# The first tile's gate and up products moved into the last three expert slots

## What was changed

The preparation of tile rows begins two slots sooner (`FIRST` 15 to 13), and the scalars and statistics of tiles 1 and 2 go into slots 16 to 18. The transpose of tile 0's rows is issued between those of weight chunks 9 and 10. One pair of tile 0's gate and up products is issued in each of the slots 16, 17 and 18, in PSUM banks 6 and 7, and the fourth after `slot_ht(18)`; `slot_y(18)` follows it. Their silu, hidden product and weighing go into the same slots on ScalarE, VectorE and GpSimd. Tile 0 uses only one pair of banks. The write-only output of the square moves to `w_junk`.

```diff
-        gate_ps, up_ps = [bank[4], bank[5], bank[2]], [bank[6], bank[7], bank[3]]
+        gate_ps, up_ps = [bank[6], bank[4], bank[2]], [bank[7], bank[5], bank[3]]
-        FIRST = NS - 4
+        FIRST = NS - 6
+        WITH_TILE = NS - 3
         def pair(n):
-            return n % 2 if n < 2 * NC else n % RING
+            return 0 if n < NC else n % RING
 # SyncE
             for c in range(3 * WN):
+                if c == 3 * WN - 2:
+                    tile_qxT(0, 0)
                 weights_T(c)
...
-            tile_qxT(0, 0)
 # GpSimd, slot t, behind the rounding of the slot's chunk
-            pool.wait_ge(lnw_in, 16)
+                if t == WITH_TILE:
+                    x_steps(1, 1)
+                    pool.wait_ge(lnw_in, 16)
+                if t == WITH_TILE + 1:
+                    x_scalars(2, 0)
+                if WITH_TILE <= t < NS:
+                    weigh(0, 0, t - WITH_TILE)
+
+            weigh(0, 0, 3)
 # ScalarE, slot t
                 u = t - FIRST - 1
+                if u == 0:
+                    act.wait_ge(w_q, 2 * WN)
                 if u in (0, 1):
                     tile_xc(u, u)
                 if u == 0:
                     tile_xi(0, 0)
                 weight_abs(t)
+                if t == WITH_TILE:
+                    act.wait_ge(b_gu, 1)
+                if t >= WITH_TILE:
+                    silu(0, 0, t - WITH_TILE)
+                if t == WITH_TILE:
+                    tile_xi(1, 1)
+                if t == WITH_TILE + 1:
+                    tile_xc(2, 0)
+                if t == WITH_TILE + 2:
+                    square(0, 0, 0)
                 slot_hh(t)
 # TensorE, slot t, behind slot_xt(t + 2)
+                if t == WITH_TILE:
+                    for i in range(2):
+                        pe.wait_ge(wT_ok[i], 16 * WN)
+                    pe.wait_ge(w_mean, 3)
+                if t >= WITH_TILE:
+                    gate_up(0, 0, t - WITH_TILE)
                 slot_y(t - 1)
             slot_ht(NS - 1)
+            gate_up(0, 0, 3)
+            slot_y(NS - 1)
 # in gate_up
-                    if w == 0 and 2 <= n < 2 * NC:
-                        pe.wait_ge(hb_ok, n - 1)
-                    if w == 0 and n > 2 * NC:
+                    if w == 0 and 1 <= n < NC:
+                        pe.wait_ge(hb_ok, n)
+                    if w == 0 and n == NC:
+                        pe.wait_ge(hl_ok, NS)
+                    if w == 0 and n == NC + 1:
+                        pe.wait_ge(added, NS)
+                    if w == 0 and n > NC + 1:
                         pe.wait_ge(hb_ok, n - RING + 1)
 # VectorE, slot t
+                if t == WITH_TILE + 1:
+                    tile_mean(2, 0)
...
+                if t >= WITH_TILE:
+                    hidden(0, 0, t - WITH_TILE)
+                if t == WITH_TILE:
+                    tile_qx(1, 1)
+                    dve.wait_ge(added, NX + 3)
+                    tile_stats(2, 0)
+                if t == WITH_TILE + 1:
+                    tile_var(2, 0)
+                if t == WITH_TILE + 2:
+                    tile_max(2, 0)
+                    tile_inv(2, 0)
                 slot_hl(t)
-                if u == 0:
-                    dve.wait_ge(added, NX + 2)
-                    dve.wait_ge(w_q, 2 * WN)
+                if u in (0, 1):
+                    dve.wait_ge(added, NX + u + 1)
```

More of the change, by code:

```diff
@@ L178, in routed_experts_then_quantised_ffn @@
         res = [CTf[:, F + i * D:F + (i + 1) * D] for i in range(2)]
-        junk = CTf[:, F + 2 * D:F + 3 * D].bitcast(BF16)
+        junk = w_junk[:, 0:F // 2]
         g_b = [S1[:, 2 * F + (4 + i) * D:2 * F + (5 + i) * D] for i in range(RING)]
@@ L599, in step @@
                     scatter(u - 3, 1 - par)
-            for u in range(NT + 3):
+            for u in range(1, NT + 3):
                 step(u, u % 2)
@@ L726, in square @@
             def square(u, par, half):
-                if u == 0:
-                    act.wait_ge(y_ok, NS)
+                act.wait_ge(w_abs, 3 * WN)
                 act.wait_ge(hb_ok, NC * u + 2 * (half + 1))
@@ L775, in _ @@
                     slot_xn(t + 3)
+            silu(0, 0, 3)
             def step(u, par):
@@ L795, in step @@
                     square(u, par, 0)
-            for u in range(NT + 1):
+            for u in range(1, NT + 1):
                 step(u, u % 2)
@@ L932, in slot_y, with gate_up @@
                 product(y_ps[s % 2], hT[s % 2], off, 1, 0).then_inc(y_ok, 1)
+            def gate_up(u, par, c):
+                if c == 0:
+                    pe.wait_ge(b_qT[par], 8 * (u - par) + 16)
+                n = NC * u + c
+                for w, ps, done in ((0, gate_ps, gate_ok), (1, up_ps, gu_ok)):
+                    if w == 0 and 1 <= n < NC:
[5 more added lines that the diff above has]
+                    if w == 0 and n > NC + 1:
+                        pe.wait_ge(hb_ok, n - RING + 1)
+                    block_w = WT[:, w * up0 + c * WCH:w * up0 + (c + 1) * WCH].rearrange(
+                        "p (c k i) -> p k c i", c=WCH // D, k=KC)
+                    for k in range(KC):
+                        last = nc.tensor.matmul(ps[pair(n)].rearrange("p (c i) -> p c i", i=P), qxT[par][:, k, :],
+                                                block_w[:, k, :, :], start=(k == 0), stop=(k == KC - 1))
+                    last.then_inc(done, 1)
             slot_xt(0)
@@ L1024, in step @@
                         down(u - 2, par, c - 1)
[L1027 to L1033, removed]
             step(1, 1)
@@ L1037, in _ @@
                 pe.wait_ge(wT_ok[i], 16 * 3 * WN // 2)
-            pe.wait_ge(added, NS)
             for u in range(2, NT + 3):
@@ L1492, in step @@
                     hidden(u, par, 2)
-                if u == 0:
-                    slot_add(NS - 1)
                 if live(u + 2):
@@ L1503, in step @@
                     tile_factor(u + 2, par)
-            dve.wait_ge(added, NS - 1)
-            step(0, 0)
+            hidden(0, 0, 3)
+            slot_add(NS - 1)
+            hidden_max(0, 0, 0)
+            tile_factor(2, 0)
             dve.wait_ge(added, NS)
```

## What the kernel has to compute

```python
x = x + _L0_xattn_ref(_layernorm(x), token_ids, ctx, ctx, ctx)   # expert e: y = (silu(x @ W[e].T) * (x @ W[e].T)) @ W[e].T
x = x + _L0_ffn_ref(_layernorm(x), w_gate, w_up, w_down, ln_weight)

# _L0_ffn_ref
h = jax.nn.silu(bit_linear(x, w_gate)) * bit_linear(x, w_up)
h = rms_norm(h, ln_weight)
return bit_linear(h, w_down)
# bit_linear: rows rounded to 8 bits by their own largest value, weights rounded to -1, 0, 1 by the mean of their absolute values
```

## Where the time went without the edit

| | |
|---|---|
| median of 3 runs | 334.93 us (334.66 to 337.38) |
| the profiled execution's own time | 335.37 us |
| its span in the profile | 333.6 us |
| mean granted TensorE clock | 0.994 |
| TensorE matmuls busy | 304.5 us, 91% |
| VectorE busy | 243.4 us, 73% |
| GpSimd busy | 231.5 us, 69% |
| ScalarE busy | 215.8 us, 65% |

### Profiler output for the unedited kernel

One profiled execution on the slowest core, in us unless ns is written; L12 is line 12 of the kernel. 1 busy time (PEld: TensorE's weight loads), 2 busy tenths in 40 slices (PEclk: granted clock), 3 DMA queues, 4 the chain that ended last, 5 costly groups with the idle time before them and its releaser, 6 DMA issues. The chain is left out here.

```text
span 333.6 us, 5619 instructions
## 1 busy us (share of the span) xinstructions
PE 304.5 (91%) x1501; PEld 151.1 (45%) x1502; DVE 243.4 (73%) x559; ACT 215.8 (65%) x303; POOL 231.5 (69%) x297
## 2 busy tenths in 40 slices
PE   1779989999999999969789999999999999999962
PEld 1526645555455555534334444444444444444421
DVE  5787875766874666735887988988989889877630
ACT  3566759767666745414679777788677786776520
POOL 2356655137677678923787799899799997899731
PEclk9989999999999999999999999999999999999999
DMA  6899599006999397740034324444235443354360
GB/s 214 324 305 391 192 310 372 8 0 96 278 211 236 64 119 199 123 83 18 16 64 79 75 67 99 107 90 88 73 88 111 95 81 80 81 110 94 75 149 31
DMA packets 77712, 44.16 MB, mean 132 GB/s; under 512 B 68145, under 2 KB 68145, under 8 KB 77553
## 3 DMA queue, kind: packets, MB, share of 16 engines
q1 hardware_dynamic: 74880, 34.62, 44.1%
q0 software_dynamic: 2800, 9.18, 7.9%
HBM read 22.81 MB, written 4.19 MB: 81 GB/s over the span
## 5 line engine op out<-in xcount | busy, mean ns | idle before, releaser
L989 PE MATMUL psum<-WT,STAGE 128*128 128x512 bf16 x512 | 120.0, 379 | 4.5 <-DMA STAGE<-STAGE 2.6
L529 POOL TENSOR_TENSOR STAGE<-STAGE 128x512 f32<-128x512 f32 x64 | 81.4, 1272 | 24.3 <-DVE STAGE L1379 23.9
L989 PEld LDWEIGHTS psum<-WT,STAGE 128*128 128x128 bf16 x512 | 49.9, 98 | 65.4 <-DVE STAGE L1379 2.9
L1004 PE MATMUL psum<-WT,CT 128*128 128x512 bf16 x256 | 64.6, 379 | 4.2 <-DMA CT<-STAGE 4.2
L1379 DVE SCALAR_TENSOR_TENSOR STAGE<-psum,sx,STAGE 128x512 f32<-128x512 f32 x64 | 47.9, 748 | 17.6 <-PE psum L989 8.5
L724 ACT ACTIVATE STAGE<-psum,sx 128x512 f32<-128x512 f32 x64 | 43.2, 676 | 17.7 <-PE psum L989 17.6
L897 PE MATMUL psum<-CT,xT 128*128 x228 | 53.6, 386 | 0.1
L897 PE MATMUL psum<-CT,hT 128*128 x228 | 52.3, 379 | 0.9 <-issue 0.9
L744 ACT ACTIVATE STAGE<-STAGE,sh 128x2048 int16<-128x2048 f32 (+1 forms) x17 | 32.2, 1901 | 28.3 <-DVE sh L1407 28.3
L1004 PEld LDWEIGHTS psum<-WT,CT 128*128 128x128 bf16 x256 | 24.8, 98 | 35.2 <-DMA CT<-STAGE 5.7
L1386 DVE TENSOR_REDUCE sh<-STAGE 128x1 f32<-128x1024 f32 x32 | 38.6, 1206 | 0.3 <-POOL STAGE L529 0.3
(11 more groups left out here) (157 smaller groups left out, 406.0 us busy)
## 6 DMA issues: line engine op xcount, KB each, us to landing
STAGE<-experts_dram SPq DMA_DIRECT2D x4, 1024.0 KB, 9.6
STAGE<-w_gate_dram SPq DMA_DIRECT2D x8, 512.0 KB, 8.9
STAGE<-w_up_dram SPq DMA_DIRECT2D x8, 512.0 KB, 8.0
STAGE<-w_down_dram SPq DMA_DIRECT2D x8, 512.0 KB, 5.0
STAGE<-ln_weight_dram SPq DMA_DIRECT2D x1, 1024.0 KB, 5.4
CT<-STAGE SPq DMA_TRANSPOSE x17, 4.3
X<-x_dram,idx POOLq DMA_INDIRECT x16, 6.5
STAGE<-STAGE SPq DMA_TRANSPOSE x16, 2.4
```

Of the source, the lines that this page charges most:

```text
L529: nc.gpsimd.tensor_tensor(hw[par][:, c * D:(c + 1) * D], h[:, c * D:(c + 1) * D], lnw[:, c * D:(c + 1) * D], ALU.mult).then_inc(hw_ok, 1)
L989: last = nc.tensor.matmul(ps[pair(n)].rearrange("p (c i) -> p c i", i=P), qxT[par][:, k, :], block_w[:, k, :, :], start=(k == 0), stop=(k ...
L1004: last = nc.tensor.matmul(d_ps[par].rearrange("p (c i) -> p c i", i=P), qT[par][:, k, :], rows_w[:, k, :, :], start=(k == 0), stop=(k == F ...
```

## A guess before measuring

The kernel was taken as bound by TensorE's back-to-back matmuls. Idle time of 1.8 plus 8.5 us, with 0.5 to 1 us left, made 11 us against 5.8, about 5 us more: 339.8 us, range 336.5 to 343.0.

## Measured

Run time went up by 2.5%.

The changed kernel took 344.82 us (median of 4 runs, 342.72 to 346.43) against 335.24 us (median of 4, 334.66 to 337.38): ratio 1.0252, 95% interval 1.0195 to 1.0309. It is slower. The profiled execution took 343.61 us with a span of 341.9 us and a mean granted clock of 0.982; before it was 335.37, 333.6 and 0.994.

What follows compares the result with a forecast made beforehand.

Steps and rivals of the forecast that it cites:

- The most that could be gained, 5.8 us: TensorE's idle time in four places near the change, 5.8 us, the most removable since no matmul is taken away.
- the four holes behind them: TensorE idle 2.62 us before the first gate and up product, then 0.59, 1.31 and 1.27 us up to tile 0's down product.
- the sum: TensorE idle time of 1.8 plus 8.5 us, and 0.5 to 1 us left: 11 us against 5.8, about 5 us more.
- A gate and up pair was put at 3.5 us: In each of three slots, 3.5 us of a gate and up pair would fill no TensorE hole.
- The old holes of 0.59 and 1.31 us: Two of TensorE's four idle places before the change, placed by the prediction before tile 2's products.
- The two new waits: TensorE idle 1.8 us in slot 14 for ScalarE's late rows, and 8.5 us more in the forecast idle time.
- 6.7 us: TensorE's wait from 132.1 us until the first pair starts at 138.8 us at best, behind chunk 9's transpose.
- Its 1.3 us for the tile scalars on GpSimd: GpSimd gets the scalars of tiles 0 and 1 ahead of chunk 9, about 1.3 us, an estimate.
- I leave 0.5 to 1 us of the old bubbles: Before the first down product, 0.5 to 1 us of TensorE's old idle time was expected to remain.

## Looking back

### Why the prediction was wrong in its size and right in its direction

**Slower was forecast, and it is slower, but by about 9.6 us and not 5: 344.82 us lies outside the range of 336.5 to 343.0 us.** The main cause was the one forecast. The DMA transpose of tile 0's rows was issued behind that of weight chunk 9, and TensorE stood 7.63 us before the first gate and up pair. With that transpose issued ahead of chunk 9's alone, and nothing else altered, the kernel took 334.27 us: the whole loss was gone. The kernel with that transpose in the earlier place is level with the kernel before (335.24 us), so the rest of the change brought no clear gain either.

**The most that could be gained, 5.8 us, was not contradicted.** TensorE had no hole in slots 16 to 18 that the moved pairs could fill, so only the four holes behind them were to be had. Two readings on the way were wrong, and neither entered the sum. A gate and up pair was put at 3.5 us; its eight matmuls take 1.89 us, and the next group starts 1.73 us after they start. The old holes of 0.59 and 1.31 us were put before tile 2's products; by the count of matmuls (eight to a pair) they stood before tile 1's third and fourth pair.

**The two new waits held, each a little too large.** For slot 14, where ScalarE waits for the factor of tile 0, 1.8 us was forecast and 1.38 us came (1.14 + 0.24). For the first pair, which waits for the two queued transposes, 8.5 us was forecast and 7.63 us came. The forecast began with 6.7 us, worked out from the times of the kernel before, and added for a later chunk 9. Its 1.3 us for the tile scalars on GpSimd was right (131.28 to 132.61 us). Chunk 9 was ready 2.8 us later than before, but TensorE also reached the pair 1.7 us later (its transposes ahead of the pair start at 133.35 us, not 131.66), and 6.7 + 2.8 - 1.7 us is 7.8 us. The wait could be computed because the path from the end of a weight chunk's rounding to the first pair took 5.0 us before and after. In the old place the path took as long, but TensorE came to the pair at 146.5 us, and in the new one at 134.0 us.

**The step that failed first: "I leave 0.5 to 1 us of the old bubbles".** 2.92 us stood there (1.07 + 0.55 + 1.30), and only the last is an old hole. The old holes of 0.59 and 1.31 us before tile 1's pairs closed. New ones came: 1.07 us before tile 0's fourth pair, which has to wait for the third hidden product because tile 0 has a single pair of banks, and 0.55 us before tile 2's first pair, which waits for the transpose of its rows. Giving tile 0's products a sooner place did not free its chain, because it is held by VectorE's order. Its third hidden product stood behind the sum of slot 17, and its two largest-value reductions behind the sum of slot 18 and behind tile 1's first product. VectorE's timeline of the changed kernel (L1242 a slot's sum, L1409 a hidden product, L1416 a reduction):

```profile
162.51 0.75 DVE L1242 SCALAR_TENSOR_TENSOR X<-psum,mask,X 128x512 f32<-128x512 f32 x1 [2.19 <-PE psum L921]
163.18 0.74 DVE L1409 SCALAR_TENSOR_TENSOR STAGE<-psum,sx,STAGE 128x512 f32<-128x512 f32 x1
...
168.50 0.75 DVE L1242 SCALAR_TENSOR_TENSOR X<-psum,mask,X 128x512 f32<-128x512 f32 x1 [1.77 <-PE psum L921]
169.17 1.21 DVE L1416 TENSOR_REDUCE sh<-STAGE 128x1 f32<-128x1024 f32 x1
...
170.49 0.75 DVE L1409 SCALAR_TENSOR_TENSOR STAGE<-psum,sx,STAGE 128x512 f32<-128x512 f32 x1
...
171.76 1.21 DVE L1416 TENSOR_REDUCE sh<-STAGE 128x1 f32<-128x1024 f32 x1
```

VectorE idles 2.19 and 1.77 us before the two sums with tile 0's work behind them. With the early transpose and these operations reordered, two of the three holes closed (1.07 and 0.54 us) and 1.32 us stayed; why that one stays no run shows.

**The second step: the sum had no term for the clock.** It counted 11 us of idle time and took every matmul at full speed. Idle time was 11.93 us, but behind the 7.63 us hole the first pair ran at a granted clock of 0.50, which is 1.2 GHz: 3.57 us in place of 1.89, 1.68 us more. Filling that hole with 32 matmuls whose result is thrown away left the wait as it was, brought the pair to 1.90 us, and the kernel took 340.84 us instead of 344.82. Of the remaining 2.3 us of that difference the profiled executions show 0.8 us arising before slot 14, ahead of the filled hole, and 0.6 us in a shorter hole before the last down product; the rest is not settled. The changed kernel's four executions range over 3.7 us with mean granted clocks of 0.975 to 0.986, where the four with the filled hole have 0.990 to 0.999.

**The sum put right** for the profiled executions: 6.14 us more idle time and 1.68 us of lower clock are 7.8 us of the 8.3 us by which the span grew. The median grew 1.3 us more than that. The two slowest of the four executions have the two lowest clocks, but only one was profiled, so where they lost it is open.

**The sooner preparation by itself** is a small part. With that alone put into the kernel before, it took 337.40 us, ratio 1.0065; its 1.3 us in slot 14 were regained by a shorter hole before the first pair. Of its profiled execution, whose span grew by 3.0 us, almost all the loss came behind the first down product: 1.2 us of idle time and small differences, and 1.7 us in the last down product at a lower clock (5.31 us against 3.63). Why the idle time grew there is open.

### What to carry to other kernels

Before work is moved sooner, follow its operands back through every queue that is worked through in order: here one transpose stood behind another that had to wait for 4 us of rounding on a third engine, and one place in that queue was worth 10.5 us (344.82 against 334.27 us). A move that only gives a chain more time brings nothing while another engine's order still puts that chain behind the old work. Price a hole of several microseconds in TensorE with the lower clock behind it as well. Another way past the queue, a transpose issued by a second engine, was not tried: the Trainium skill, "DMA: Bandwidth & Descriptors", section "Latency and other measured facts", says that two DMA transposes in flight on different queues corrupt both outputs and must be serialised, and no run here shows it.

### What the runs showed of the hardware

- Behind a hole of 2.62 us in the kernel before, eight matmuls took 1.89 us, full speed; behind the hole of 7.63 us in the changed kernel, eight took 3.57 us.
- The tail can lose the clock too, and the 1.7 us that it costs is as much as the reordering of VectorE gained in the profile. With the early transpose and VectorE reordered, after two holes of 1.25 and 1.96 us with 14 filling matmuls between them, the last sixteen matmuls took 5.31 us; behind holes of 1.21 and 1.80 us in the changed kernel they took 3.63 us, and in the kernel before 3.63 us behind one of 2.64 us. In the kernel with VectorE reordered seven of ten executions had a mean clock of 0.984 to 0.988 and took 333.9 to 334.9 us, and the three at 0.992 to 0.993 took 330.8 to 333.4 us. So the length of a hole alone does not tell which level the next matmuls get.
